# Storing the padding rows of the expert table in the router's stretch instead of in the first attention

## The diff under test

The tile `nowhere` is made in the router's block and no longer in the first stage. Its stores, now two DMAs of 39 x 128 rows, are issued by SyncE behind the loads of the router and of the quantized weights, and ahead of the eight stores of x to `x_sum`. The attention has no stores of padding rows any more. The scatter waits for the two DMAs.

```diff
 def first_stage(...):
             @block.gpsimd
             def _(pool):
-                if nowhere is not None:
-                    nc.gpsimd.memset(nowhere[:, :, :], 0.0).then_inc(cleared, 1)
-                    pool.wait_ge(cleared, 1)
-                    nc.gpsimd.iota(nowhere[:, :, D], [[P, ST]], base=B * S, channel_multiplier=1,
-                                   allow_small_or_imprecise_dtypes=True).then_inc(cleared, 1)
-                    pool.wait_ge(cleared, 2)
                 weights.blank(nc.gpsimd)
...
 def moe_route(...):
+        nowhere = sb("nowhere", [P, ST, ZW])
...
                 fp4.load(sp)
+                sp.wait_ge(nowhere_made, 2)
+                rows = z_rows.rearrange("(i t p) w -> t p i w", t=ST, p=P)
+                for t in range(ST):
+                    sp.dma_start(rows[t], nowhere[:, t, :].unsqueeze(1).broadcast_to([P, SLOT_TILES, ZW])
+                                 ).then_inc(filled, 16)
                 for b in range(B):
                     sp.dma_start(x_sum[b * S:(b + 1) * S, :].rearrange("(t p) d -> p t d", p=P),
                                  x_sb[:, b * TB:(b + 1) * TB, :]).then_inc(x_kept, 16)
...
             @block.gpsimd
             def _(pool):
+                nc.gpsimd.memset(nowhere[:, :, :], 0.0).then_inc(nowhere_made, 1)
+                pool.wait_ge(nowhere_made, 1)
+                nc.gpsimd.iota(nowhere[:, :, D], [[P, ST]], base=B * S, channel_multiplier=1,
+                               allow_small_or_imprecise_dtypes=True).then_inc(nowhere_made, 1)
...
         def scatter(pool):
-            pool.wait_ge(filler_done[0], filler_done[1])
+            pool.wait_ge(filled, 16 * ST)
...
 def cross_attention_blocks(...):
-            nowhere = layer.enter_context(nc.sbuf_tensor("nowhere", [P, ST, ZW], F32))
-            rows = z_rows.rearrange("(i t p) w -> t p i w", t=ST, p=P)
-            third = SLOT_TILES // FILLS
-            fill = [[(rows[t][:, n * third:(n + 1) * third, :],
-                      nowhere[:, t, :].unsqueeze(1).broadcast_to([P, third, ZW]), filler) for t in range(ST)]
-                    for n in range(FILLS)]
...
-            attention(nc, x_sb, ident, shift, rstd, context_t, weights, "l0", fill)
+            attention(nc, x_sb, ident, shift, rstd, context_t, weights, "l0")
```

More of the change, by code:

```diff
@@ L182, in split, with first_stage @@
             self.nc.vector.tensor_tensor(lo, raw[...], hi.bitcast(F32), ALU.subtract)
-def first_stage(nc, x_sb, shift, rstd, x_in, x_load, turn, plain, weights, tag, nowhere=None):
+def first_stage(nc, x_sb, shift, rstd, x_in, x_load, turn, plain, weights, tag):
     with ExitStack() as ctx:
@@ L189, in first_stage @@
         weights.stage(ctx)
-        cleared = ctx.enter_context(nc.semaphore(f"cleared_{tag}"))
         with nc.Block() as block:
@@ L1252 @@
 ZW = D + 2
-FILLS = 3
-assert SLOT_TILES % FILLS == 0
 HC = HX // P
@@ L1278, in scatter_rows, with moe_route @@
                                  z[:, c % NT, :], None).then_inc(scattered[half], 16)
-def moe_route(nc, x_sb, ident, shift, rstd, route_in, routed, filler_done, z_rows, x_sum, tile_expert, fp4_in,
+def moe_route(nc, x_sb, ident, shift, rstd, route_in, routed, z_rows, x_sum, tile_expert, fp4_in,
               fp4_kept):
@@ L1338, in moe_route @@
         x_kept = sem("x_kept")
+        nowhere_made = sem("nowhere_made")
+        filled = sem("filled")
         chain_sem = sem("chain")
@@ L1874, in cross_attention_blocks @@
         ident_load = ctx.enter_context(nc.semaphore("ident_load"))
-        filler = ctx.enter_context(nc.semaphore("filler"))
         x_load = [ctx.enter_context(nc.semaphore(f"x_load{b}")) for b in range(B)]
@@ L1883, in cross_attention_blocks @@
         with ExitStack() as layer:
-            nowhere = layer.enter_context(nc.sbuf_tensor("nowhere", [P, ST, ZW], F32))
-            rows = z_rows.rearrange("(i t p) w -> t p i w", t=ST, p=P)
-            third = SLOT_TILES // FILLS
-            fill = [[(rows[t][:, n * third:(n + 1) * third, :],
-                      nowhere[:, t, :].unsqueeze(1).broadcast_to([P, third, ZW]), filler) for t in range(ST)]
-                    for n in range(FILLS)]
             weights = AttentionWeights(nc, layer, "l0", (wq0, wk0, wv0, wo0), (bq0, bk0, bv0, bo0))
-            first_stage(nc, x_sb, shift, rstd, x_in, x_load, 0, [(ident, identity, ident_load)], weights, "a0", nowhere)
-            attention(nc, x_sb, ident, shift, rstd, context_t, weights, "l0", fill)
+            first_stage(nc, x_sb, shift, rstd, x_in, x_load, 0, [(ident, identity, ident_load)], weights, "a0")
+            attention(nc, x_sb, ident, shift, rstd, context_t, weights, "l0")
         layernorm_stats(nc, x_sb, shift, rstd, "f0")
@@ L1902, in cross_attention_blocks @@
                 moe_route(nc, x_sb, ident, shift, rstd, (router_w, router_b, before, expert, slot_tile), routed,
-                          (filler, 16 * ST * FILLS), z_rows, x_sum, tile_expert, (w_gate, w_up, w_down), fp4_kept)
+                          z_rows, x_sum, tile_expert, (w_gate, w_up, w_down), fp4_kept)
                 moe_experts(nc, ident, tile_expert, routed, (w1, b1, w2, b2), z_rows, x_sum)
```

## What the kernel has to compute

```python
x = x + xattn0(layernorm(x), ctx_512)            # x (8, 512, 256), ctx (8, 512, 128), 16 heads
x = x + moe(layernorm(x))                        # top 2 of 8 experts, 256 -> 1024 -> 256
x = x + xattn1(layernorm(x), ctx_512)
x = x + fp4_ffn(layernorm(x))                    # 256 -> 704 -> 256

# moe
logits = x @ router_w + router_b
gating = softmax(where(in_top_2, logits, -1e30))
h = relu(einsum('td,edh->eth', x, w1) + b1)
y = einsum('eth,ehd->etd', h, w2) + b2
out = einsum('etd,te->td', y, gating)
```

## Baseline

| | us |
|---|---|
| median of 3 runs | 1993.68 |
| lowest and highest run | 1991.04, 2001.34 |
| the profiled execution's own time | 2002.89 |
| its span in the profile | 2001.0 |
| share of the span: TensorE, VectorE, ScalarE, GpSimd busy | 85%, 79%, 60%, 39% |
| share of the 16 DMA engines' span: SyncE's queue q1, ScalarE's queue q10 (the padding rows, 10.30 MB) | 40.2%, 2.1% |
| padding rows: six DMAs of 1677 KB, median from issue to landing | 15.6 |
| x to `x_sum`: eight DMAs of 512 KB, median from issue to landing | 8.5 |

### Profiler output for the unedited kernel

One profiled execution on the slowest core, in us unless ns is written; L12 is line 12 of the kernel. 1 busy time (PEld: TensorE's weight loads), 2 busy tenths in 40 slices (PEclk: granted clock), 3 DMA queues, 4 the chain that ended last, 5 costly groups with the idle time before them and its releaser, 6 DMA issues. The chain is left out here.

```text
span 2001.0 us, 32744 instructions
## 1 busy us (share of the span) xinstructions
PE 1697.4 (85%) x11222; PEld 1173.8 (59%) x11222; DVE 1575.6 (79%) x2632; ACT 1192.0 (60%) x1782; POOL 773.0 (39%) x606
## 2 busy tenths in 40 slices
PE   2999999989571099999999972899999999399997
PEld 1444444444331099999999971344444444289997
DVE  4778888878484078999999974788888887489996
ACT  2467777766431067777777742377777777355653
POOL 3222222330006757777777653112111220035453
PEclk9789999999875599999999995699999999689999
DMA  5744444464035377777777744544444441200000
GB/s 159 206 109 119 123 117 127 116 181 118 1 130 190 117 236 216 214 224 218 226 226 222 214 109 141 147 120 119 115 125 119 125 111 40 90 6 21 18 21 21
DMA packets 180356, 262.94 MB, mean 131 GB/s; under 512 B 19488, under 2 KB 115232, under 8 KB 180256
## 3 DMA queue, kind: packets, MB, share of 16 engines
q1 hardware_dynamic: 155872, 232.65, 40.2%
q0 software_dynamic: 14304, 18.69, 4.5%
q10 hardware_dynamic: 10080, 10.30, 2.1%
HBM read 168.90 MB, written 92.16 MB: 130 GB/s over the span
## 5 line engine op out<-in xcount | busy, mean ns | idle before, releaser
L547 DVE TENSOR_REDUCE mx_l<-side_bank_l 128x1 f32<-128x512 f32 x1024 | 653.1, 684 | 141.7 <-PE side_bank_l L638 130.1
L473 ACT ACTIVATE probs_l<-s_bank_l 128x1024 f32<-128x1024 f32 x512 | 503.0, 1023 | 133.7 <-PE s_bank_l L629 129.4
L638 PE MATMUL side_bank_l<-ks_l,qs_l 48*128 48x512 f32 x1024 | 387.7, 483 | 27.9 <-DMA ks_l<-rowsK_l 24.6
L638 PEld LDWEIGHTS side_bank_l<-ks_l,qs_l 48*128 48x128 f32 x1024 | 169.2, 192 | 295.7 <-DVE mx_l L547 170.4
L629 PE MATMUL s_bank_l<-qs_l,ks_l 49*128 49x512 f32 x1024 | 271.9, 444 | 11.1 <-DMA qs_l<-mrow_l 9.7
L647 PE MATMUL o_bank_l<-probs_l,v_ones_l 128*32 128x512 f32 x2048 | 274.6, 610 | 0.1
L1660 POOL TENSOR_TENSOR e_w_lo<-e_w_raw,e_w_hi 128x512 fp32r<-128x512 f32 x152 | 224.6, 1621 | 15.7 <-ACT e_w_hi L1706 13.8
L1754 DVE TENSOR_TENSOR e_w_lo<-e_w_raw,e_w_hi 128x512 fp32r<-128x512 f32 x160 | 202.8, 1270 | 21.9 <-ACT e_w_hi L1706 21.9
L1706 ACT ACTIVATE e_w_hi<-e_w_raw 128x512 fp32r<-128x512 f32 x312 | 193.7, 623 | 30.1 <-DMA e_w_raw<-w_dram 29.5
L1718 ACT ACTIVATE e_h_bank<-e_h_bank,e_b 128x256 f32<-128x256 f32 x312 | 139.0, 445 | 108.1 <-PE e_h_bank L1805 107.4
L1803 PE MATMUL e_h_bank<-e_zT_hi,e_w_hi 128*128 128x256 f32 x624 | 178.9, 287 | 2.6 <-DVE e_zT_lo L1759 1.5
(11 more groups left out here) (238 smaller groups left out, 3528.4 us busy)
## 6 DMA issues: line engine op xcount, KB each, us to landing
e_w_raw<-w_dram SPq DMA_DIRECT2D x78, 1024.0 KB, 8.3
qs_l<-rowsQ_l SPq DMA_DIRECT2D x128, 192.0 KB, 3.5
ks_l<-rowsK_l SPq DMA_DIRECT2D x128, 192.0 KB, 4.5
rowsK_l<-k_hi_l SPq DMA_DIRECT2D x64, 256.0 KB
rowsQ_l<-q_hi_l SPq DMA_DIRECT2D x64, 256.0 KB
z_rows<-nowhere ACTq DMA_DIRECT2D x6, 1677.0 KB, 15.6
e_z<-z_rows SPq DMA_DIRECT2D x39, 258.0 KB, 2.8
rowsK_l<-k_lo_l SPq DMA_DIRECT2D x32, 256.0 KB
```

The source lines that it names most:

```text
L473: nc.scalar.activation(probs[:, kt, 2 * pl:2 * pl + 2, :], s_bank[u % 2][:, :, :], ACT.Exp, scale=SCALE).then_inc(over("E"), 1)
L547: nc.vector.tensor_reduce(mx[:, g, at:at + 1], bank_of["X", (g, j), b][:, :], AX_X, ALU.max).then_inc(over("RX"), 1)
L638: nc.tensor.matmul(bank_for(b, "X", g, j)[:, :], qs[rows_of, 2 * g + pl, t * P:(t + 1) * P], ks[rows_of, 2 * g + pl, :], start=True, stop= ...
```

## A guess before measuring

The prediction took TensorE, stalled by late DMAs, to bound the first attention and VectorE to end the router's block. 1993.7 - 13 + 2 gave 1982.7, forecast as 1983 us, with 1975 to 1996 us in 8 cases of 10.

## Timing with the edit

Run time stayed within half a per cent, up by 0.36%.

| | before | after |
|---|---|---|
| median of 20 runs each, us | 1997.18 | 2004.64 |
| lowest and highest, us | 1989.45, 2001.34 | 1993.45, 2009.53 |
| span of the profiled execution, us | 2001.0 | 2003.0 |
| first attention ends (statistics behind it begin), us | 536.76 | 524.11 |
| from there to the release of the router's block, us | 67.6 | 82.0 |

The kernel became slower by a ratio of 1.0036, 95% interval 1.0023 to 1.0049, which is 7 us. The forecast was 1983 us.

What follows compares the result with a forecast made beforehand.

Steps and rivals of the forecast that it cites:

- VectorE sets the end of the router's block and the stores could hide behind it: Router's block: VectorE ends it at 604.0 us, x lands at 604.5 us behind 27.5 us of padding; 2 us counted.
- the last store of x is issued only when the padding ahead of it is through: Router's block, SyncE's queue: 10.30 MB of padding at 374 GB/s puts the last issue of x at 596.0 us.
- the scatter behind the block keeps its length: Scatter behind the router's block: its length was to stay the same, with no time added.
- padding in the attention makes TensorE wait: First attention: moving the stores gives back up to 15 us of idle time and lower clock; 13 us counted.
- The sum: Whole kernel: 1993.7 us less 13 in the attention plus 2 in the router's block, 1982.7 us.
- The strongest way to a slower time: Router's block and scatter 16 us later with padding at 240 GB/s, 43 us; attention's stalls stay; 2009 us in all.

## Looking back

### Why the prediction was wrong

The main cause: the padding, 10.30 MB in rows of 1032 bytes, went at only 235 GB/s on average once it stood in the router's block, so that it took about 44 us, and the stores of x behind it were issued and landed late. SyncE ends the block only with them. The block grew from 67.6 to 82.0 us, by 14.4 us, while VectorE, which had set its end, was idle for 14.48 us. With rows of 1056 bytes and the rest of the changed kernel as it was, the padding took about 31 us, the block 70.5 us, and the kernel 0.9991 of the time before (0.9979 to 1.0003), where the change had brought it to 1.0036 (1.0023 to 1.0049).

- **That VectorE sets the end of the router's block and the stores could hide behind it: right in mechanism, wrong by the size of one term.** The forecast took the padding at the rate of the stores of x, 374 GB/s, hence 27.5 us, and charged the block 2 us. The padding took about 44 us and the block 14.4 us more. Where the rate came near that of x, 341 GB/s with 1056-byte rows, the block was 70.5 - 67.6 = 2.9 us longer than before, which is about what was forecast. The 374 GB/s came from the time in which the stores of x were issued, not from their transfer; that the transfer itself shows 384 is luck. The profile before already held a warning of which the forecast made nothing: the padding's DMAs took 15.6 us each for 1677 KB, though there they shared the DMA engines with the attention's transfers. The Trainium skill, "DMA: Bandwidth & Descriptors", section "Specifications", gives 512 bytes as the least transfer for full rate. This trace does not agree for 1032-byte rows, which went at 187 to 213 GB/s most of the time beside 384 for the 1024-byte pieces of x.

- **That the last store of x is issued only when the padding ahead of it is through: right, and counted.** The forecast set that issue back by the padding's 27.5 us. Counted from the end of the attention, the issue ended 568.49 - 536.76 = 31.7 us later before and 599.03 - 524.11 = 74.9 us later after, a delay of 43.2 us, which is about the padding's time. The issue alone is enough to hold the block: with the wait for x moved a block later the block was still 6.9 us longer than before, because SyncE was issuing until 598.74 us while VectorE was through at 592.2 us. That the scatter behind the block keeps its length was right too, 90.8 us from its first to its last DMA where it had taken 90.5.

- **That padding in the attention makes TensorE wait: right in mechanism, but sized from one execution.** The forecast counted 13 us from idle time beside two waits of 3.66 and 4.90 us for the row of maxima, and from a lower clock. Such waits add up to 9.7, 4.9 and 2.9 us in three traces with padding in the attention, and to at most 0.4 us in five traces of kernels without it. In the first pair of traces the attention did end 12.7 us earlier. But a second trace of the same kernel before had its end 9.5 us earlier than the first. With padding in the attention it ended at 536.8, 529.7 and 527.2 us; without it, in the five, at 520.5 to 525.9 us, median 524.2. The middle of the former less that of the latter is 5.5 us. The trace that the forecast was read from had the longest waits of the three, and the times beside it could have warned: that execution took 2002.89 us where the three timed runs had a median of 1993.68. The clock was only in part the padding's doing: in the stretch from 70 to 115 us it was 0.80, 0.87 and 0.89 with padding and 0.80 to 0.91 without, in the stretch from 430 to 475 us 0.92 to 0.96 against 1.00. The timed medians give a gain of the same order, if the stages behind the block are taken to be as long as before: what the kernel lost in all, less what its router's block lost in its trace, is 7.5 - 14.4 = -6.9 us with the change itself, 3.6 - 6.9 = -3.3 us with the wait for x moved out of the block, and -1.6 - 2.9 = -4.5 us with 1056-byte rows. With the padding stored in both places it is 11.9 - 11.8 = 0.1 us: no gain where the attention keeps its padding.

- **The sum.** The forecast was 1993.7 - 13 + 2. By the traces it is 5.5 us of gain against 14.4 us of loss, 8.9 us slower; measured were 7.5 us, with an interval of about 4.6 to 9.8. Another 3.5 us of the miss lie in the start: 1993.7 was a median of 3 runs, and that of 20 runs is 1997.18. The strongest way to a slower time that the forecast named did have a padding at 240 GB/s and 43 us, and that came; it had been tied to an attention without gain, and the range given ended at 1996 us all the same.

What stays open is why 1032 bytes are so slow. A row start off a multiple of 32 bytes is not it, because rows of 1060 bytes went at 303 to 323 GB/s; rows that both begin and end inside a 32-byte piece are not it by themselves, because rows of 1048 bytes, with the same pattern, went at 314 to 328. It comes with the row's length or with the distance of rows that are under way at the same time, and no run here parts these two. The Trainium skill, "DMA: Bandwidth & Descriptors", section "Latency and other measured facts", reports that the distance between rows in DRAM can halve the rate of copies, at distances of large powers of two. Here 16 to 28 bytes more per row raised it from 235 to over 300 GB/s, but whether for that reason no run shows.

### What to carry to other kernels

Before a transfer is moved under another stage, its time is to be taken from its own rows and shapes, not from the rate of a neighbour with other row lengths: the 1032-byte rows here moved at 235 GB/s beside 384 for the 1024-byte pieces of x, and a few more bytes per row (1048 to 1060) brought them to over 300. What stands behind the transfer in the same queue, and who waits for that, moves with it: here the stores of x and with them the end of the block. A wait that comes and goes between executions is not to be booked as a gain from one trace: against the attention's end without padding, 524.2 us, the two traces of the kernel before give a gain of 12.6 and of 3.0 us, and the forecast had read only the first. Where the profiled execution is slower than the timed runs beside it, that is a reason to take a second trace.

### What the runs showed of the hardware

- The rate of a large store from SBUF to DRAM changed with the row length, and with the distance of the rows that goes with it, in a way that I had not expected: 1024 bytes (x) 384 GB/s, 1032 bytes 235 on average, in a repeating pattern of about 310 to 330 and 187 to 213, 1048 bytes 314 to 328, 1056 bytes about 341 and flat, 1060 bytes 303 to 323. Two more traces with 1032-byte rows (the later wait, the padding twice) had 247 and 256 on average over 40 us. The DMA engines' share was full in all of them.
- The issue of DMAs is held back by the transfers ahead of them: eight stores of 512 KB took 11.22 us to issue behind the loads of the weights alone and 35.33 us behind 10.30 MB more.
- The same program does not take the same time in its middle. In the two traces of the kernel before, the stretch from the first scatter to the last output of the experts took 1191.1 - 605.1 = 586.0 and 1172.9 - 595.6 = 577.3 us (last and first starts, by the tile views of these two kernels' `e_y` and `z_rows`), and the whole execution was 2002.89 and 1984.84 us. What makes the difference no run shows; two runs of this kernel on one chip were 1984.84 and 1991.49 us. A single pair of traces is worth no more than that for a change of a few microseconds.
